# Transposes of the identity in TensorE's waits among the first convolutions

### What does this kernel compute?

```python
def _L0_cond_ref(u, length, log_dt, C, log_A_real, A_imag, D):
    u_m = u * mask[:, None, :]
    kernel = _get_kernel(log_dt, C, log_A_real, A_imag, Lq)     # (32, 512)
    y = irfft(rfft(u_m, n=2 * Lq) * rfft(kernel, n=2 * Lq))[..., :Lq]
    return (y + u_m * D[:, None]) * mask[:, None, :]

def _L1_cond_ref(x, W_gate, W_up, W_down, A_gate, B_gate, A_up, B_up, A_down, B_down, lora_indices, layer_idx):
    gate = lora_add(x @ W_gate.T, x, A_gate, B_gate)            # 512 -> 1376
    up = lora_add(x @ W_up.T, x, A_up, B_up)
    act = silu(gate) * up
    return lora_add(act @ W_down.T, act, A_down, B_down)        # 1376 -> 512

x = x + _L0_cond_ref(...)
x = x + _L1_cond_ref(...)
```

### Which lines change?

A helper issues a given number of transposes of the 128x128 identity into the bank `td`. They come after no wait of their own and signal nothing; nothing reads what they write. Ten stand ahead of the first convolution, four ahead of the third, seven ahead of the fourth, twelve ahead of the wait for the whole preparation, and six ahead of the adapters' products: 39 in all, each once in a run.

```diff
+FILLED = {("C", 0): 10, ("C", 2): 4, ("C", 3): 7, ("R",): 12}
...
+        def keep_busy(count):
+
+            for _ in range(count):
+                pe.transpose(self.td_ps[0][:, 0:P], ident[:, :], ident[:, :])
+
         for step in self.plan:
+            if self.stacked and step in FILLED:
+                keep_busy(FILLED[step])
             if step[0] == "W":
...
             elif step[0] in "UCX":
                 ssm(0, -1, step)
+        if self.stacked:
+            keep_busy(6)
         lora_in(-1)
         first_weights(0)
```

### What does the profiler show before the change?

How to read it: one execution, slowest core, us unless ns; L and a number is a source line. 1 busy time by engine, 2 the same in 40 slices (tenths; PEclk the granted TensorE clock), 3 DMA queues, 4 the chain that set the end, 5 groups by cost and what they waited for, 6 DMA issues and landing times.

```text
span 1075.4 us, 12943 instructions
## 1 busy us (share of the span) xinstructions
PE 1030.4 (96%) x4827; PEld 856.4 (80%) x4827; DVE 540.5 (50%) x725; ACT 418.0 (39%) x638; POOL 70.3 (7%) x61
## 2 busy tenths in 40 slices
PE   3678999999999999999999999999999999999997
PEld 3567888878887888878888788878888788887886
DVE  6876344464436454473545644374444644454333
ACT  4646333453325332353324533254233543344231
POOL 3600000010000100010000100001000100000000
PEclk9889999999999999999999999999999999999999
DMA  5920010020000210020100200010100201000001
GB/s 170 252 63 27 1 40 1 1 78 20 20 0 10 68 32 7 0 78 0 39 0 0 78 20 20 0 55 23 39 0 0 78 3 36 0 0 40 1 1 39
DMA packets 23172, 35.94 MB, mean 33 GB/s; under 512 B 4046, under 2 KB 11018, under 8 KB 22122
## 3 DMA queue, kind: packets, MB, share of 16 engines
q1 hardware_dynamic: 23146, 35.62, 10.8%
HBM read 27.14 MB, written 8.47 MB: 33 GB/s over the span
## 4 chain that ended last, share of the span: by engine, by line
PE 82%; DVE 6%; ACT 6%; issue 2%; DMA 1%; SPq 1%; DVEq 0%; ACTq 0%
PE ring L1239 16%; PE ring L1241 15%; PE ring L1240 15%; PE down L1241 7%; PE down L1240 7%; PE down L1239 7%; PE ring L1305 7%; PE td L1240 2%; PE td L1241 2%; PE td L1239 2%; PE ring L1269 1%; ACT low_hi L638 1%; ACT low_lo L631 1%; ACT low_hi L630 1%; DVE resid L1107 1%
## 5 line engine op out<-in xcount | busy, mean ns | idle before, releaser
L1239 PE MATMUL ring<-xT_hi,wgs_hi 128*128 128x512 f32 x704 | 277.9, 395 | 3.7 <-DVE silu L1079 3.7
L1240 PE MATMUL ring<-xT_lo,wgs_hi 128*128 128x512 f32 x704 | 274.3, 390 | 0.0
L1241 PE MATMUL ring<-xT_hi,wgs_lo 128*128 128x512 f32 x704 | 274.3, 390 | 0.0
L1079 DVE TENSOR_TENSOR silu<-silu,ring 128x512 f32<-128x512 f32 (+1 forms) x88 | 60.5, 687 | 254.9 <-PE ring L1305 254.4
L1239 PEld LDWEIGHTS ring<-xT_hi,wgs_hi 128*128 128x128 f32 x704 | 132.5, 188 | 34.1 <-DVE silu L1079 7.2
L670 ACT CAST act_hi<-silu 128x512 fp32r<-128x512 f32 (+1 forms) x88 | 54.7, 621 | 260.8 <-DVE silu L1079 260.8
L1241 PEld LDWEIGHTS ring<-xT_hi,wgs_lo 128*128 128x128 f32 x704 | 132.2, 188 | 28.0
L1240 PEld LDWEIGHTS ring<-xT_lo,wgs_hi 128*128 128x128 f32 x704 | 132.3, 188 | 26.6
L1239 PE MATMUL down<-wds_hi,act_hi 128*128 128x512 f32 (+1 forms) x352 | 137.6, 391 | 0.0
L1241 PE MATMUL down<-wds_hi,act_lo 128*128 128x512 f32 (+1 forms) x352 | 137.1, 390 | 0.0
L1240 PE MATMUL down<-wds_lo,act_hi 128*128 128x512 f32 (+1 forms) x352 | 137.1, 389 | 0.0
(11 more groups left out here) (183 smaller groups left out, 1166.9 us busy)
## 6 DMA issues: line engine op xcount, KB each, us to landing
toep<-kernel_rows SPq DMA_DIRECT2D x32, 256.0 KB, 3.7
x_in<-in_x SPq DMA_DIRECT2D x28, 256.0 KB, 3.4
out_x<-resid SPq DMA_DIRECT2D x7, 1024.0 KB, 4.5
stage<-in_L_cond_W_gate SPq DMA_DIRECT2D x10, 256.0 KB, 3.8
stage<-in_L_cond_W_up SPq DMA_DIRECT2D x10, 256.0 KB, 4.2
stage<-in_L_cond_W_down SPq DMA_DIRECT2D x10, 256.0 KB, 4.8
resid<-in_x SPq DMA_DIRECT2D x1, 1024.0 KB, 7.7
out_x<-resid SPq DMA_DIRECT2D x4, 256.0 KB, 2.2
```

What stands on the lines that cost most here:

```text
L1079: dve.tensor_tensor(silu, silu, self.bank(t, ("u", fc))[0:rows, 0:tok], ALU.mult)\
L1239: pe.matmul(out, lh, rh, start=start, stop=False)
L1240: pe.matmul(out, lh, rl, start=False, stop=False)
L1241: return pe.matmul(out, ll, rh, start=False, stop=stop)
```

### How long did it take before?

| what | value |
|---|---|
| median of three runs | 1078.33 us |
| profiled execution | 1077.17 us, span 1075.4 us |
| TensorE busy | 1030.4 us (96%) |
| VectorE, ScalarE busy | 540.5 us (50%), 418.0 us (39%) |
| granted TensorE clock, 55 to 60 us and 65 to 70 us | 1.00 |
| granted clock, 60 to 65 us | 0.66 |
| granted clock, 75 to 80 us and 80 to 85 us | 0.73 and 0.66 |
| granted clock, each stretch from 85 to 140 us | 1.00 |
| TensorE busy in 55 to 60 us, 75 to 80 us, 80 to 85 us | 2.42, 3.46, 3.65 us |

### What was predicted before the run?

The prediction took a chain between TensorE and VectorE, with TensorE partly at its lower clock, as the bound. Gains of 0.83, 0.87 and 0.8 us sum to 2.5 us, giving 1075.8 us, between 1073.9 and 1078.3 us.

### Did it help?

Run time stayed within half a per cent, down by 0.26%.

The changed kernel takes 1077.11 us (median of ten runs, 1074.82 to 1077.95), and the kernel before, run beside it, 1079.55 us (ten runs, 1076.97 to 1081.3). The ratio is 0.9974 with a 95% interval of 0.9963 to 0.9985: 2.8 us less, with room for 1.6 to 4.0 us.

What follows compares the result with a forecast made beforehand.

Steps and rivals of the forecast that it cites:

- The convolutions, forecast at 1.7 us: First and fourth convolutions: full clock brings 0.83 us at the first with its transposes and 0.87 us at the fourth.
- 0.83 us on the first convolution: The convolution saves 0.59 us, the first quarter of the transposes behind it 0.24 us; VectorE had been idle 3.40 us.
- 0.87 us on the fourth: Fourth convolution: gets about 1.3 us shorter, but counts only 0.87 us, which is what VectorE lost to it.
- The cap: Each full-clock gain counts only as far as VectorE stood idle for it; at the fourth convolution 0.87 of 1.3 us.
- the fillers would delay nothing: TensorE's waits of 1.9 to 2.7 us: transposes of 0.1 to 0.23 us fit almost wholly, delaying at most a few tenths.
- The X transposes, forecast at 0.8 us: Sixteen transposes after the big wait run in half the time, bringing 0.8 us of VectorE's wait of 1.10 us.
- the 0.46 us forecast: First four of the sixteen transposes after the big wait: they come 0.46 us sooner at full clock.
- the way to the other side: Fillers cover about half of each wait, leave the clock unchanged and delay convolutions up to 1 us: 1079.3 us.
- The sum: All three full-clock places together: 2.5 us saved; the main loop only begins that much earlier.

### Why was the prediction right, and one term of it was not?

**The main cause.** The change saves 2.8 us of 1079 us (ratio 0.9974, 0.9963 to 0.9985) because TensorE runs more of the stretch ahead of the loop at its full clock of 2.4 GHz instead of 1.2 GHz: in the trace above all the first and the fourth convolution, and what stands right behind the first. From the first convolution to the X transposes (the turning of the convolved sequences) the trace shows 20.00 us instead of 21.72 us, with the granted clock at 1.00 throughout both convolutions, where it averaged 0.73 and 0.55 before. Instructions alone don't do it: with 39 transposes of 32x32 at the same places, the clock fell to 0.50 in both convolutions again, that part took 21.89 us, and the whole kernel 0.9998 of the time before (0.9982 to 1.0015). The fillers at the convolutions don't do it alone either: with those 21 the kernel took 0.9994 of the time before (0.9983 to 1.0004), and in the trace 1.35 us of the 1.86 us gained there were lost behind them. With the last six added to the 21 it took 0.9979 (0.9969 to 0.9989). With only the 18 later fillers it took 0.9984 (0.9971 to 0.9997). So the higher clock is shown, and how the 2.8 us divides among the places is not.

**The convolutions, forecast at 1.7 us.** The prediction put 0.83 us on the first convolution with the transposes behind it, and 0.87 us on the fourth, since VectorE waited no longer for it. Measured are 1.72 us for both. From the first convolution to the first block of the adapters' B factors that VectorE moves behind it, the traces show 2.94 us instead of 3.86 us, 0.92 us less; from there to VectorE's last two blocks 14.43 us (64.57 to 79.00) instead of 15.38 us (63.30 to 78.68), 0.95 us less; 0.15 us are lost again from there to the X transposes (2.63 us instead of 2.48 us). The cap was right: the fourth convolution itself got 1.3 us shorter (1.94 us instead of 3.25 us), and VectorE's idle time of 0.87 us ahead of those blocks vanished. That the fillers would delay nothing was right too: behind the ten fillers a wait of 1.39 us is left, behind the seven 1.10 us. (The ten stand ahead of the first convolution, the seven ahead of the fourth.)

**The X transposes, forecast at 0.8 us: the term that was mis-sized.** The prediction took it that the sixteen transposes behind TensorE's longest wait would run in half the time. With the 12 fillers in that wait they don't: the granted clock from their start to their end averages 0.59 (0.55 before), and this part takes 4.79 us instead of 5.06 us, 0.27 us less. The first four do come sooner, with VectorE's first split 1.46 us behind the start instead of 1.92 us, the 0.46 us forecast (1.47 us without the 12, so it isn't theirs); then the clock falls, and some of that is lost again. The 12 stand at the beginning of the wait and leave 2.16 us of it empty at its end. With 28 fillers, which leave 0.30 us, the clock stayed at 1.00 and the part took 4.33 us: 0.73 us saved, close to the 0.8 us forecast for full clock. So the size of the effect at full clock was right, and what failed was the step that 12 fillers are enough for it. The prediction had itself named, as the way to the other side, that the fillers cover only about half of each wait; at this wait that is what happened. Why they were not enough stays open: without the fillers at the convolutions, the same 12 left 1.96 us empty, and the clock stayed at 1.00 all the same (4.33 us), in one trace. Without the 12, and with all others, the time from the first convolution to the first product that waits for silu was 38.63 us, as with them (38.64 us; 40.63 us before the change), and the kernel took 0.9979 of the time before: beside the others they bring nothing that these traces show.

**What the prediction didn't see.** It counted no gain for the last six fillers, ahead of the adapters' products, since the trace of before showed full clock there. Taken against the kernel before, that is so: from these products to the first one that waits for silu it took 13.85 us before and after. But in the trace of the changed kernel without these six, the adapters' products, which stand on the path, began at a granted clock of 0.50, and the same part took 16.30 us. With the 21 fillers at the convolutions alone they began at 0.50 too (15.20 us). In both traces the clock fell a little later than before, within the X transposes, and the slow spell reached into these products: the fall had moved. On average it probably costs less than in this trace: the profiled execution without the six was the second longest of ten (1080.27 us, median 1078.25 us), and those ten give 0.9980 (0.9968 to 0.9993), some 0.6 us from the 0.9974 with all fillers and within the noise.

**The sum.** 2.5 us forecast, 1.99 us in the pair of traces (40.63 to 38.64 us), 2.8 us (1.6 to 4.0 us) by the ratio; 1075.8 us forecast from the 1078.33 us known then, 1077.11 us measured beside a kernel before of 1079.55 us. What the difference between 1.99 and 2.8 us is made of stays open: it lies within the interval, and a single trace shows one sequence of falls, while the runs average over several. The kernel with only the later fillers shows how they vary: its fourth convolution stayed at full clock with no filler ahead of it. That 2.8 us stands so near to 2.5 us is in part luck: in the traces the X transposes gave 0.27 us instead of 0.8 us, and no other term that the prediction named made up for it.

**The rule on transposes.** In these traces fillers that are transposes kept the clock at 1.00: ten of them in 1.26 us, 0.13 us each, and both convolutions behind them at full speed. The Trainium skill, "TensorE: Matmul & The Clock Gate", Part 4 on the PE-mode transpose, says that the full clock doesn't engage for transposes because they don't count as TensorE being busy in the same way. By that rule the fillers would have left the 40.63 us as they were. The trace disagrees, for these transposes of fp32 data, which took it to 38.64 us, and the measurement decides.

### What carries over to other kernels?

Where TensorE waits for one or two microseconds at a time in a stretch that passes between engines, look at the granted clock in fine windows behind each wait: here a convolution cost 2.54 to 3.25 us instead of 1.94 us. Filler work must be more than a count of instructions (39 of 32x32 brought nothing) and should leave little of the wait empty: behind some 1.1 and 1.4 us left empty the convolutions stayed at full clock in every trace with these fillers, while behind some 2 us the X transposes fell in two traces (2.16 and 1.97 us) and stayed up in one (1.96 us). It must also be followed through to the next step on the path, since a fall that is only moved can land where it costs more. What it is worth is capped by how long the next engine stood idle for TensorE: of 1.3 us saved in the fourth convolution, some 0.9 us reached VectorE. And where the falls vary between executions, a single trace per kernel shows what happened once; what a group of fillers is worth has to come from the timed runs.

### What was not expected of the hardware?

- The same wait can end at either clock: with a wait of 1.40 us ahead of them, the adapters' products began at 1.00 in the kernel before and at 0.50 with only the 21 fillers at the convolutions (0.79 us for their first product instead of 0.49 us). Whether that comes from the work further ahead or varies by execution, one trace of each doesn't show.
- The place of a fall varies between traces of nearly the same code. The fourth convolution fell to 0.50 before and with 32x32 fillers, and stayed at 1.00 with only the later fillers, behind a wait of 1.90 us.
- The steps ahead of the change differ by as much as the change brings: the first convolution began at 59.44 us in the profile before and between 61.21 and 62.85 us in the profiles with fillers. Between the profiles before and after, 1.45 us of the 2.19 us come from sixteen products at 45 us, at a clock of 1.00 in the one and 0.50 in the other. On the other side, the time from the first wait for silu to the end is 975.1 to 975.4 us in all eight.
- VectorE's first split of the gate weights took 1.22 us in the profile before, where it overlapped GpSimd's masking of a sequence by about 0.1 us, and 1.93, 1.99 and 2.21 us in three of the changed kernels, where it overlapped it by 0.85 to 1.13 us; TensorE waited 0.26 to 0.55 us for these weights there, and not before.
